# A five-stage layer on one core: first norms by thirds, small columns in PSUM, base stores moved, last scatter and last products rearranged

### What is the reference?

```python
xn = ln_over_channels(x)                     # eps 1e-6
FQ = freq_filter(xn)                         # 255-level rounding, FFT, 4x4 frequencies cut out, inverse, abs
query = Wq @ FQ + bq; value = Wv @ xn + bv
mask  = 1 * max_over_rows(query)             # softmax over a batch of one is 1
x = x + value + value * mask
t = tokens(x)                                # 9216 x 256
n = ln_over_row(t)                           # eps 1e-5
w = n @ wr + br; sel = top_4607(w)
y = gelu(n[sel] @ w1 + b1) @ w2 + b2
out = t + n; out[sel] += y * w[sel]
```

### Which lines change?

1. Stage 1, step 0: the moments and norm of third 0 are made as soon as its four tiles have statistics; thirds 1 and 2 follow as a second group.
2. The last step's value products: thirds 0 and 1 at the end of stage 1, third 2 where third 0 was; ScalarE's copies of them move likewise.
3. Stage 3: the small per-row columns (statistics, sums, reciprocal, rstd, router weight) lie in bank 7 of PSUM, and the moments are five linked steps instead of four.
4. All 18 base stores are issued behind the last row store and the weight loads.
5. Stage 5: the last scatter has 128 rows instead of 127 (the spare slot repeats another token of the batch), and the last third's four tiles have a PSUM bank, a semaphore step and a scatter each.

```diff
@@ sync engine
                 load_inv(k, 2)
-                store_base(k - 4)
-            store_rows(STEPS - 4)
-            store_base(STEPS - 4)
-            with sp.Fori(STEPS - 3, STEPS) as k:
+            with sp.Fori(STEPS - 4, STEPS) as k:
                 store_rows(k)
-                store_base(k)
-
-            sp.wait_ge(base_out, 16 * NCHUNK)
+
             sp.wait_ge(table_out, 16 * NCHUNK)
+            sp.wait_ge(s3_base, NCHUNK)
             sp.dma_start(w1_raw[:, :, :], w1.rearrange("(h p) n -> p h n", p=P)).then_inc(w_in, 16)
             sp.dma_start(w2_raw[:, :, :], w2.rearrange("(t p) n -> p t n", p=P)).then_inc(w_in, 16)
+            with sp.Fori(0, STEPS) as k:
+                store_base(k)
@@ GpSimd, the last scatter
-                        for jj in range(2):
-                            pool.wait_ge(s5_res, 2 * (THIRDS * f + b) + jj + 1)
-                            scatter(b, short=True, js=(2 * jj, 2 * jj + 1))
+                        for j in range(TPC):
+                            pool.wait_ge(s5_res, 2 * (THIRDS * f + b) + j + 1)
+                            scatter(b, js=(j,))
@@ ScalarE
-            sd1_of(0)
-            for b in range(THIRDS):
-                stage1(0, b, held=b >= 1, kept=b >= 2)
+            act.wait_ge(s0_stats, 4)
+            act.activation(small[:, 1, 0:TPC], small[:, 0, 0:TPC], ACT.Sqrt).then_inc(s0_sd, 1)
+            stage1(0, 0, held=False, kept=False)
+            sd1_of(0, cs=slice(TPC, TPS))
+            hold_v(0, 0)
+            normalise(0, 1)
+            stage1(0, 2)
...
             hold_v(STEPS - 1, 2)
+            keep_value(STEPS - 1, 0)
+            keep_value(STEPS - 1, 1)
...
-            keep_value(STEPS - 1, 0)
+            keep_value(STEPS - 1, 2)
@@ VectorE
-            for b in range(THIRDS):
-                statistics1(0, b)
-            moments(0, EPS_C, s1_stats, N1)
-            norm(0)
+            third, others = slice(0, TPC), slice(TPC, TPS)
+            statistics1(0, 0)
+            moments(0, EPS_C, s0_stats, N1, cs=third)
+            rstd(0, s0_stats, N1, s0_sd, cs=third)
+            dve.scalar_tensor_tensor(small[:, 5, third], mean[:, third], -1.0, small[:, 4, third], ALU.mult, ALU.mult).then_inc(s0_norm, 1)
+            statistics1(0, 1)
+            statistics1(0, 2)
+            moments(0, EPS_C, s1_stats, N1, cs=others)
+            norm(0, cs=others)
...
+            def moments3(k):
+                n = N3 * k
+                dve.wait_ge(s3_stats, n + 1)
+                dve.tensor_reduce(sums_ps, stats_ps.rearrange("p t (e s) -> p t s e", e=2)[:, :, 1:3, :], AX.X, ALU.add).then_inc(s3_stats, 1)
+                dve.wait_ge(s3_stats, n + 2)
+                dve.tensor_scalar(mean, sums_ps[:, :, 0], 0.5, None, ALU.mult)
+                dve.tensor_scalar(var_ps, sums_ps[:, :, 1], 1.0 / C, EPS_T, ALU.mult, ALU.add).then_inc(s3_stats, 1)
+                dve.wait_ge(s3_stats, n + 3)
+                dve.tensor_tensor(small[:, 9, :], stats_ps[:, :, 1], mean, ALU.subtract)
+                dve.scalar_tensor_tensor(spread_ps, stats_ps[:, :, 4], -1.0, mean, ALU.mult, ALU.add).then_inc(s3_stats, 1)
+                dve.wait_ge(s3_stats, n + 4)
+                dve.tensor_tensor(small[:, 11, :], small[:, 9, :], spread_ps, ALU.mult).then_inc(s3_stats, 1)
+                dve.wait_ge(s3_stats, n + 5)
+                dve.tensor_tensor(small[:, 0, :], small[:, 11, :], var_ps, ALU.add).then_inc(s3_stats, 1)
+
+            def rstd3(k):
+                n = N3 * k + 6
+                dve.wait_ge(s3_sd, k + 1)
+                dve.reciprocal(inverse_ps, small[:, 1, :]).then_inc(s3_stats, 1)
...
+                dve.scalar_tensor_tensor(rstd_ps, small[:, 6, :], 1.5, inverse_ps, ALU.add, ALU.mult).then_inc(s3_rstd, 1)
...
-                    ins = dve.bn_stats(stats[:, TPC * b + j, :], row(k, b, j)[:, 0:C])
+                    ins = dve.bn_stats(stats_ps[:, TPC * b + j, :], row(k, b, j)[:, 0:C])
...
-                        moments(k - 2, EPS_T, s3_stats, N3)
+                        moments3(k - 2)
...
+            def last_results():
+                c = THIRDS * FSTEPS - 1
+                place_idx(FSTEPS - 1, THIRDS - 1, ahead=False)
+                dve.wait_ge(scat[THIRDS - 2], 16 * TPC * FSTEPS)
+                dve.wait_ge(s5_base, c + 1)
+                for j in range(TPC):
+                    dve.wait_ge(s5_y, 2 * c + j + 1)
+                    dve.scalar_tensor_tensor(res[:, j, :], ps[:, LAST_BANKS[j], 0:C], got[THIRDS - 1][:, j, C + 3:C + 4],
+                                             got[THIRDS - 1][:, j, 0:C], ALU.mult, ALU.add).then_inc(s5_res, 1)
@@ TensorE
             transpose1(STEPS - 1, 2)
+            value(STEPS - 1, 0)
+            value(STEPS - 1, 1)
...
-            value(STEPS - 1, 0)
+            value(STEPS - 1, 2)
             pe.wait_ge(s2_done, 1)
...
-                    if isinstance(k, int) and k == 0 and b + 1 < THIRDS:
-                        value(STEPS - 1, b + 1)
                     query(k, b)
```

More of the change, by code:

```diff
@@ L58 @@
 BLOCKS = TILES // BLOCK
+LAST_BANKS = (4, 5, 2, 3)
 def frequencies():
@@ L92 @@
 at = 0
-for name, width in (("ident", P), ("sel_0", P), ("sel_1", P), ("mask_0", 3), ("mask_1", 3), ("mask_b", 3), ("part", 1), ("magic", 1)):
+for name, width in (("ident", P), ("last", 1), ("sel_0", P), ("sel_1", P), ("mask_0", 3), ("mask_1", 3), ("mask_b", 3), ("part", 1), ("magic", 1)):
     CF[name] = (at, at + width)
@@ L180, in layer_kernel @@
         gate = ps[:, 7, C:C + TPC * THIRDS * GROUPS].rearrange("p (j n) -> p j n", j=TPC)
+        ps_free = C + TPC * THIRDS * GROUPS
+        stats_ps = ps[:, 7, ps_free:ps_free + 6 * TPS].rearrange("p (t n) -> p t n", n=6)
+        sums_ps, spread_ps, var_ps, inverse_ps, rstd_ps, weight_ps = (
+            ps[:, 7, at_:at_ + n] for at_, n in zip(np.cumsum([ps_free + 6 * TPS, 2 * TPS] + [TPS] * 4).tolist(), [2 * TPS] + [TPS] * 5))
+        sums_ps = sums_ps.rearrange("p (s t) -> p t s", s=2)
         def query_bank(b, jj):
@@ L275, in layer_kernel @@
         s1_norm = sem("s1_norm")
+        s0_stats = sem("s0_stats")
+        s0_sd = sem("s0_sd")
+        s0_norm = sem("s0_norm")
         s1_vtok = sem("s1_vtok")
@@ L309, in layer_kernel @@
         s3_sd = sem("s3_sd")
+        s3_rstd = sem("s3_rstd")
         s3_tail = sem("s3_tail")
@@ L345, in layer_kernel @@
         N1 = 8
-        N3 = 8
+        N3 = 9
         block = ctx.enter_context(nc.Block())
@@ L501, in gather, with scatter @@
                                             bass.IndirectOffsetOnAxis(idx_get[:, b, j:j + 1].bitcast(u32), 0)).then_inc(arrived[j] if arrived else got_in[b], 16)
-            def scatter(b, short=False, js=range(TPC)):
+            def scatter(b, js=range(TPC)):
                 for j in js:
-                    n = KEEP - P * (FT - 1) if short and j == TPC - 1 else P
-                    pool.indirect_dma_start(out[:, :], bass.IndirectOffsetOnAxis(idx_put[0:n, b, j:j + 1].bitcast(u32), 0),
-                                            res[0:n, j, :], None).then_inc(scat[b], 16)
+                    pool.indirect_dma_start(out[:, :], bass.IndirectOffsetOnAxis(idx_put[:, b, j:j + 1].bitcast(u32), 0),
+                                            res[:, j, :], None).then_inc(scat[b], 16)
             pool.wait_ge(table_out, 16 * NCHUNK)
@@ L537, in earlier, with sd1_of @@
                 return k + (b - n) // THIRDS, (b - n) % THIRDS
-            def sd1_of(k):
+            def sd1_of(k, cs=slice(0, TPS)):
                 act.wait_ge(s1_stats, N1 * k + 4)
-                act.activation(small[:, 1, :], small[:, 0, :], ACT.Sqrt).then_inc(s1_sd, 1)
+                act.activation(small[:, 1, cs], small[:, 0, cs], ACT.Sqrt).then_inc(s1_sd, 1)
             def normalise(k, b):
-                if b == 0:
+                if isinstance(k, int) and k == 0:
+                    if b == 0:
+                        act.wait_ge(s0_norm, 1)
+                    elif b == 1:
+                        act.wait_ge(s1_norm, 1)
+                elif b == 0:
                     act.wait_ge(s1_norm, k + 1)
@@ L627, in sd_of @@
             def sd_of(k):
-                act.wait_ge(s3_stats, N3 * k + 4)
+                act.wait_ge(s3_stats, N3 * k + 6)
                 act.activation(small[:, 1, :], small[:, 0, :], ACT.Sqrt).then_inc(s3_sd, 1)
@@ L645, in stage3 @@
                             squares_of(k, b + 1)
-                            if isinstance(k, int) and k == 0:
-                                keep_value(STEPS - 1, b + 1)
                         elif ahead:
@@ L712, in _, with moments @@
         def _(dve):
-            def moments(k, eps, steps, per):
+            def moments(k, eps, steps, per, cs=slice(0, TPS)):
                 n = per * k
                 dve.wait_ge(steps, n + 1)
[L717 to L720, removed]
+                even, odd = stats[:, cs, 1:3], stats[:, cs, 4:6]
```

(90 more changed lines are left out.)

### What did one profiled run look like?

One profiled execution on the slowest core, in us unless ns is written; L12 is line 12 of the kernel. 1 busy time (PEld: TensorE's weight loads), 2 busy tenths in 40 slices (PEclk: granted clock), 3 DMA queues, 4 the chain that ended last, 5 costly groups with the idle time before them and its releaser, 6 DMA issues.

```text
span 614.6 us, 8361 instructions
## 1 busy us (share of the span) xinstructions
PE 464.7 (76%) x2577; PEld 358.5 (58%) x2588; DVE 435.0 (71%) x1103; ACT 254.1 (41%) x401; POOL 192.1 (31%) x156
## 2 busy tenths in 40 slices
PE   0699983879999999995000064999999999999960
PEld 0588872654555454442000062798988988988960
DVE  6599998972043999999778866987667677667310
ACT  1699994654334467663451101433133133133100
POOL 3425455003126544651100006104144154152050
PEclk9999998897999999998555555999999999999995
DMA  8950000011018579987967002001021021021010
GB/s 285 300 204 0 0 0 1 0 51 36 18 34 138 103 183 235 297 217 194 266 274 257 0 2 78 27 0 53 19 70 43 27 70 45 27 69 35 1 61 9
DMA packets 34058, 57.28 MB, mean 93 GB/s; under 512 B 3686, under 2 KB 24428, under 8 KB 33900
## 3 DMA queue, kind: packets, MB, share of 16 engines
q1 hardware_dynamic: 20588, 37.93, 17.8%
q0 software_dynamic: 13440, 18.96, 15.4%
HBM read 33.13 MB, written 23.74 MB: 93 GB/s over the span
## 4 chain that ended last, share of the span: by engine, by line
PE 45%; DVE 27%; issue 10%; DMA 9%; ACT 3%; DVEq 2%; POOL 2%; SPq 0%; ACTq 0%; POOLq 0%
PE ps L1362 17%; PE ps L1376 15%; DMA rows<-in_x 7%; PE ps L1199 6%; DVE stats L896 3%; DVE arena L919 3%; DVE vabs L829 2%; DVE qmax L868 2%; DVE stats L767 2%; PE ps L1330 2%; ACT arena L550 2%; DVE rows L887 1%; POOL out_tokens L506 1%; PE ps L1343 1%; DVE arena L1012 1%
## 5 line engine op out<-in xcount | busy, mean ns | idle before, releaser
L500 POOL DMA_INDIRECT got<-token_table,idx_get x36 | 37.1, 1029 | 182.6 <-DVE res L1145 97.7
L683 ACT ACTIVATE act_out<-ps,b_s 128x512 f32<-128x512 f32 x72 | 49.4, 688 | 90.5 <-PE ps L1362 89.8
L1199 PE MATMUL ps<-wq_s,arena 128*128 128x256 f32 x288 | 82.1, 406 | 0.7 <-ACT arena L625 0.7
L1376 PE MATMUL ps<-w_hi,hid_hi 128*128 128x256 f32 x288 | 81.4, 283 | 0.0
L1376 PE MATMUL ps<-w_lo,hid_hi 128*128 128x256 f32 x288 | 80.8, 281 | 0.0
L1376 PE MATMUL ps<-w_hi,hid_lo 128*128 128x256 f32 x288 | 80.8, 281 | 0.0
L1199 PE MATMUL ps<-wv_s,arena 128*128 128x256 f32 x288 | 71.9, 400 | 0.0
L477 POOL TENSOR_TENSOR arena<-arena 128x512 f32<-128x512 f32 x36 | 47.3, 1405 | 71.0 <-ACT arena L617 71.0
L1199 PEld LDWEIGHTS ps<-wv_s,arena 128*128 128x128 f32 x288 | 55.0, 199 | 8.4 <-issue 0.6
L1362 PE MATMUL ps<-ln_hi,w_hi 128*128 128x512 f32 x144 | 58.0, 403 | 1.2 <-ACT ln_hi L689 0.8
L1362 PE MATMUL ps<-ln_lo,w_hi 128*128 128x512 f32 x144 | 57.8, 402 | 0.0
(11 more groups left out here) (167 smaller groups left out, 893.5 us busy)
## 6 DMA issues: line engine op xcount, KB each, us to landing
token_table<-rows SPq DMA_DIRECT2D x18, 520.0 KB, 3.8
rows<-in_x SPq DMA_DIRECT2D x18, 512.0 KB, 5.1
rows<-in_x POOLq DMA_DIRECT2D x18, 512.0 KB, 8.0
out_tokens<-vabs SPq DMA_DIRECT2D x18, 512.0 KB, 6.1
arena<-in_inv_basis SPq DMA_DIRECT2D x18, 256.0 KB, 3.0
w_raw<-in_w SPq DMA_DIRECT2D x2, 1024.0 KB, 6.2
arena<-in_fwd_basis SPq DMA_DIRECT2D x1, 1242.0 KB, 7.1
got<-token_table,idx_get POOLq DMA_INDIRECT x36, 2.9
```

What stands on the lines that cost most here:

```text
L500: pool.indirect_dma_start(got[b][:, j, :], None, table[:, :], bass.IndirectOffsetOnAxis(idx_get[:, b, j:j + 1].bitcast(u32), 0)).then_inc( ...
L683: act.activation(act_out[:, t % 4, :], ps[:, 2 + t % 2, :], ACT.Gelu_apprx_tanh, bias=b1_s[:, t:t + 1]).then_inc(s5_gelu, 1)
L1199: ins = pe.matmul(o, lhs[:, h * CHUNK + j * P:h * CHUNK + (j + 1) * P], w[:, h, :], start=bias is None and h == 0, stop=h == HALVES - 1)
L1376: ins = pe.matmul(o, x[b][:, t, js], w[:, t, :], start=t == 0 and x is hid_hi and w is w2_hi, stop=last)
```

### How long did it take before?

| | before |
|---|---|
| time, median of 3 runs | 614.97 us (612.36 to 616.12) |
| the profiled execution's own time | 616.28 us |
| its span | 614.6 us |
| busy: PE, DVE, ACT, POOL | 464.7, 435.0, 254.1, 192.1 us |
| moved by DMA | 57.28 MB, mean 93 GB/s |
| DMA rate in the slices 246 to 261, 307 to 323, 323 to 338, 338 to 353 us | 297, 274, 257, 0 GB/s |
| landing of an `out_tokens<-vabs` store, median | 6.1 us |
| landing of a `rows<-in_x` load issued by GpSimd, median | 8.0 us |

### Did it help?

Faster: a run takes 4.7% less time than it did.

The changed kernel takes 585.05 us (median of 4, 584.52 to 587.11) against 614.88 us before: a ratio of 0.9526, with a 95% interval of 0.9496 to 0.9556. That is 29.8 us less. The profiled execution took 584.81 us, its span 582.8 us (before: 616.28 and 614.6 us), so the two traces differ by 31.8 us.

A forecast was written before the change was run, and what follows sets the result against it. The prediction took VectorE or TensorE to bound nearly every stage. Its five terms, 3 + 10 + 5 + 4 + 2 = 24 us, gave 591 us, range 582 to 602 us.

The forecast's parts named there:

- the largest term: Entry of stage 3: moving two value thirds of the last step to the end of stage 1 gains about 10 us.
- the last scatter: End of stage 5: issue at 0.97 us instead of 2.55 saves 1.5 us, tilewise results half a us; gain 2 us.
- The inheritance: Entry of stage 3: the first query inherits the low clock, so about 10 us come out instead of 12.9.
- results made tile by tile: Stage 5, last third: tilewise results gain half a us.
- The loop of stage 3: Small operations with a PSUM operand don't wait: 2 us for each of four steps, limited by TensorE to 5 us.
- The end of stage 3: Base stores no longer share queues with the accumulating load; of 5.0 us VectorE idle, about 4 us go.
- The worry that the stores might not fit into stage 4: Stage 4: 13.1 MB take 44 to 51 us against 52, just fitting; at only 200 GB/s the gathers start 15 us late.
- The rate of the forecast: Stage 4: last rows, weights and all bases, 13.1 MB, move at 257 to 300 GB/s in 44 to 51 us.
- The start: Stage 1, step 0: with the first third's norm ready alone, ScalarE starts some 5 us earlier; gain about 3 us.

### Why was the prediction right, and where a step of it missed?

The forecast was 591 us in a range of 582 to 602; measured are 585.05 us. The direction held, and so did the largest term, with its mechanism. One term, the last scatter, was too small by a factor of four. Its 5.9 us are most of the 7.8 us by which the forecast's 24 us fall short of the 31.8 us between the two traces; the other terms came out 1.5, 1.0 and 0.6 us above the forecast and 0.9 us below it.

The main cause of the gain is the last step's value products, which left the entry of stage 3. TensorE was the chain there from 145 to 199 us, and two thirds of the last step's value products stood in it, which could be made where TensorE idled, at the end of stage 1. The forecast said about 10 us, from 7.8 and 5.1 us for the two thirds less the low clock that the first query would inherit. The first third took 8.2 us in the chain before (146.22 to 154.42 us), not 7.8. The inheritance held: the changed kernel's first query runs at 2.00 us for four products. With that one part in the kernel before, the stretch from the first inverse product to the last query maximum fell from 143.8 to 132.8 us, 11.0 us, and the kernel took 604.80 us against 614.13 us. With only that part taken back out of the changed kernel, the stretch grew by 7.9 us. The difference of 3 us fits the low-clock stretch at this entry, which that one trace did not have: 6.9 us at half the clock cost some 3.4 us, an estimate.

The last scatter was forecast at 2 us: 1.5 from its issue time (2.55 us where the others take 0.97) and 0.5 for results made tile by tile. It gained 7.9 us. This is the step that failed: the forecast priced the issue and put the landing at nothing. The issue gave 1.6 us as forecast, and the other 6.3 us came behind it. In the trace before, the last scatter took 10.5 us to land and the others 2.4 us in the median, and the span ran for 17.1 us from the start of its issue. With 127 rows put back alone, those 17.1 us returned (9.2 us in the changed kernel) and the kernel took 592.78 us; with 112 rows it took 584.37 us. So it is the count of 127 rows, at which the DMA engines' share is about that of one engine of sixteen, and not the mere lack of a row.

The loop of stage 3 was forecast at 5 us and gave 4.0 us. The reason held: with the small columns put back into SBUF alone, VectorE's operation on 12 columns waits for GpSimd's addition to end (1.97 us instead of 0.17), and the stretch of stage 3 grows from 128.7 to 132.7 us. The forecast also had it that only part of 4 x 2 us would show, because another engine takes over; it named TensorE at 20.4 us a step. The step became 21.0 us where the chain leaves TensorE, and the timeline shows what is added: GpSimd issues the accumulating load of a third, which waits for VectorE's gate, ahead of the addition of squares that ScalarE and then TensorE need. The Trainium skill's page "SBUF — State Buffer", section "SBUF: two separate sides", says that VectorE operations in a two-port mode, or with two SBUF inputs beside a GpSimd operation that reads SBUF, share an exclusive port pair with GpSimd, and that the loser blocks for the whole instruction. The traces agree for the addition of two SBUF columns (in the kernel before) and the scaling of one (with the columns put back), which end 0.05 and 0.2 us after GpSimd's operation, and a reduction of SBUF columns in the same stretch took 0.20 us without waiting.

The end of stage 3 was forecast at 4 us, as the 5.0 us that VectorE waited for the last accumulating load, less a remainder. It gained 4.6 us, and the wait is 0.0. With the base stores put back between the row stores alone, the last load took 14.5 us to land instead of 9.5 at most, VectorE waited 4.2 us, and 4.3 us came back. The worry that the stores might not fit into stage 4 was too dark: the forecast took 257 to 300 GB/s, the DMA engines moved 368 GB/s in the first 19 us, and they were done at about 331 us, 15 us ahead of the indices. Here is that stretch of the changed kernel (window; busy us and count of PE, PEld, DVE, ACT, POOL; clock; DMA share; GB/s):

```profile
301.00:320.00 19.00, 1.31 (x7) 0.72 (x7) 15.77 (x44) 5.20 (x4) 0.00 (x0) 0.50 0.97 368
320.00:335.00 15.00, 0.80 (x6) 0.47 (x6) 12.96 (x44) 0.00 (x0) 0.00 (x0) 0.50 0.74 301
331.00:333.00 2.00, 0.00 (x0) 0.00 (x0) 1.97 (x3) 0.00 (x0) 0.00 (x0) 0.50 0.00 0
335.00:346.00 11.00, 9.94 (x72) 9.64 (x72) 5.71 (x15) 0.00 (x0) 0.00 (x0) 0.50 0.01 1
```

The rate of the forecast was read from slices that had mixed traffic or were not filled, and was no bound.

The start, where the first third's norm is made alone so that ScalarE reaches its second root earlier, was forecast at 3 us. VectorE's reciprocal behind that root came 3.7 us earlier, and stage 1 ended 4.5 us earlier. The moved value products stand in this stage too, and two runs tell them apart. With them back in their old place in the changed kernel, stage 1 ended 4.2 us earlier than before (at 100.3 us, not 104.5). With them moved alone, in the kernel before, it ended 0.8 us earlier (103.7) and the reciprocal hardly moved (27.72 us, not 27.84). So the start itself gave 3.7 to 4.2 us. No run took it back alone. The 0.5 us for results made tile by tile was not run by itself either: from the first result of the last third to the last scatter's issue it is 5.5 us before and 5.1 us after, but the whole of stage 5 up to that issue is 0.3 us longer, so it does not show in the time.

The parts add up: 4.5 + 11.0 + 4.1 + 4.6 + 7.9 - 0.3 = 31.8 us between the traces (the stretch from the first inverse product to the last query maximum fell by 15.1 us; 4.1 is what is left of it behind the 11.0 of the value products, and 4.0 what the columns cost when put back; 4.5 is the end of stage 1). They stand in stages that follow each other, and none was taken back by the next. The medians differ by 29.8 us; the profiled execution of the kernel before was slower than its others.

### What carries over to other kernels?

Price a DMA by its landing as well as its issue, above all the last one of a kernel, and look at the maximum beside the median: one scatter of 127 rows instead of 128 cost 8 us here. Where a chain is one engine for 50 us, look for work in it that has no reader soon and that fits a gap earlier on. A tiny operation that takes a microsecond may be waiting for something, as here: compare it with its twin in a stretch where the other engines are still. And stores that nobody reads belong in a stage that moves nothing, if their bytes at the rate of the fullest slice fit in it; here that rate, 297 GB/s, was below what the stage then reached.

### What did the runs show of the hardware?

- A scatter of 127 rows issues in 2554 ns and lands in 10.4 us at a DMA share of about 0.05; with 112 or 128 rows it is at most 1154 ns, with landings under 5 us.
- TensorE's clock falls to 0.5 (1.2 GHz) 3 to 5 us after the first inverse product in all traces here but one, though in the changed kernel TensorE was busy for 16.4 of the 20.4 us ahead of the fall (120.0 to 140.4 us). How long it stays low differs between executions with the same instructions ahead of it: from 140.4 to 147.3 us in the changed kernel, but from 142.2 to 162.7 us in the profiled execution with the 112-row scatter (590.22 us, where its median is 584.37). In the kernel before it is 146.3 to 153.2 us, and in the kernel with the value products put back it does not fall at the entry at all. Between those first two executions stage 3 up to the last query maximum differs by 6.6 us (135.3 against 128.7 us), and 13.6 us more at half the clock cost some 6.8 us, an estimate. That is as much as a part of the change, so a single execution can't price such a part. The 112-row kernel, three windows:

```profile
146.00:150.00 4.00, 4.00 (x10) 2.13 (x9) 0.69 (x1) 0.63 (x1) 0.45 (x1) 0.50 0.00 0
150.00:154.00 4.00, 4.00 (x9) 0.99 (x8) 0.69 (x1) 1.02 (x1) 0.14 (x1) 0.50 0.00 0
162.00:164.00 2.00, 2.00 (x8) 0.95 (x6) 0.69 (x1) 0.00 (x0) 0.00 (x0) 0.82 0.00 0
```

- The DMA engines moved 397 GB/s over a whole slice of 14.6 us, nearly all of it base stores of 512 KB each, more than the 297 GB/s of the fullest slice of stage 3 before.
